# First-layer attention: keys projected once for two pairs of heads, and the units in another order

### What does this kernel compute?

```python
q = qkv[..., :Q_DIM].reshape(B, S, 32, 64).transpose(0, 2, 1, 3)
k = qkv[..., Q_DIM:Q_DIM + KV_DIM].reshape(B, S, 16, 64).transpose(0, 2, 1, 3)
v = qkv[..., Q_DIM + KV_DIM:].reshape(B, S, 16, 64).transpose(0, 2, 1, 3)
k = jnp.repeat(k, 2, axis=1)
v = jnp.repeat(v, 2, axis=1)
scores = jnp.einsum('bhqd,bhkd->bhqk', q, k) / 8 + slopes[:, None, None] * rel
attn = softmax(where(causal, scores, -inf))
x = x + einsum('bhqk,bhkd->bhqd', attn, v).reshape(B, S, Q_DIM) @ W_out
# then x + ffn, x + attention of 16 heads (second layer), x + mixture of experts
```

### What was edited?

In the first layer the units of two neighbouring pairs are interleaved: pair 0 and pair 1 of batch entry 0, then both of batch entry 1. The first unit of such two ("keyed") projects the keys of both pairs at once: the weights of two key heads lie side by side, and the result has the keys of the first pair in partitions 0 to 63 and those of the second in 64 to 127. ScalarE and VectorE copy each half of the partitions to the tile of its unit, in two instructions of 64 partitions each. Two transfers then copy each tile's filled half to its other half (high and low part together). The second unit projects only queries, in the first score area. Key tiles get one more buffer; the probability tiles are cut to the length they use, and the scratch of the norm goes to memory that is free at the time. The second layer keeps its order and its projections.

```diff
+    def place(self, u):
+        if self.shared:
+            return u // 4 * 2 + u % 2, u // 2 % 2
+        return u // 2, u % 2
+    def keyed(self, u):
+        return not self.shared or u % 2 == 0
+    def slot(self, u, m):
+        return m % 2 if self.keyed(u) else 0
...
+    def split_parts(self, u, m):
+        if m % 2 == 0 and self.shared:
+            return tuple((rows, *(x[rows] for x in self.split_of(u + j, m)))
+                         for j, rows in enumerate((slice(0, D), slice(D, P))))
+        return ((slice(0, P), *self.split_of(u, m)),)
...
-            for twice in range(2):
-                sp.dma_start(raw[:, 1, twice * D:(twice + 1) * D], self.w_k[:, p * D:(p + 1) * D]).then_inc(loaded, 16)
+        if self.shared:
+            if p % 2 == 0:
+                sp.dma_start(raw[:, 1, :], self.w_k[:, p * D:(p + 2) * D]).then_inc(loaded, 16)
...
+    def swap(self, sp, u, half):
+        sp.wait_ge(self.split_lo, self.split_count(u, 2 * half) + 1)
+        low, high = slice(0, D), slice(D, P)
+        first, second = (self.keys_of(u + j, half).bitcast(F32) for j in range(2))
+        sp.dma_start(first[high, :, :], first[low, :, :]).then_inc(self.swapped, 16)
+        sp.dma_start(second[low, :, :], second[high, :, :]).then_inc(self.swapped, 16)
...
             if t % 4 == 0:
                 wait(pe, self.split_lo, self.split_count(u, 1 if t == 0 else 3) + 1)
+                if self.shared:
+                    pe.wait_ge(self.swapped, self.swap_count(u, t // 4))
...
-            for pj in self.projected(s)[:1]:
+            for pj in self.projected(s, 0):
                 project(*pj)
             if (q := self.outed(s)) is not None:
                 out(q)
-            for pj in self.projected(s)[1:]:
+            for pj in self.projected(s, 1):
                 project(*pj)
...
             wait(act, self.projects, self.split_count(u, m) + 1)
-            nc.scalar.activation(self.split_of(u, m)[0][:], core.S[m % 2][:, 512:1024], ACT.Copy)\
-                .then_inc(self.split_hi, 1)
+            for rows, hi, lo in self.split_parts(u, m):
+                part = nc.scalar.activation(hi, core.S[self.slot(u, m)][rows, 512:1024], ACT.Copy)
+            part.then_inc(self.split_hi, 1)
...
-            hi, lo = self.split_of(u, m)
             wait(dve, self.split_hi, self.split_count(u, m) + 1)
-            nc.vector.tensor_tensor(lo[:], core.S[m % 2][:, 512:1024], hi[:].bitcast(F32), ALU.subtract)\
-                .then_inc(self.split_lo, 1)
+            for rows, hi, lo in self.split_parts(u, m):
+                part = nc.vector.tensor_tensor(lo, core.S[self.slot(u, m)][rows, 512:1024], hi.bitcast(F32),
+                                               ALU.subtract)
+            part.then_inc(self.split_lo, 1)
```

More of the change, by code:

```diff
@@ L84, in __init__ @@
         self.xn = [sb(f"xn{k}", [P, LANES, C]) for k in range(3)]
-        self.square_of = sb("square_of", [P, LANES, C])
+        self.square_of = None
         self.sum, self.neg_mean, self.squares = sb("sum", [P, NT]), sb("neg_mean", [P, NT]), sb("squares", [P, NT])
@@ L161, in square @@
             t = G % 4 * LANES + n
-            tile = self.core.nc.scalar.activation(self.square_of[:, n, :], self.core.x[:, t, :], ACT.Square,
+            tile = self.core.nc.scalar.activation(self.square_of[n], self.core.x[:, t, :], ACT.Square,
                                                   bias=self.neg_mean[:, t:t + 1], accum_out=self.squares[:, t:t + 1])
@@ L221, in __init__ @@
         self.alibi = slopes is not None
+        self.shared = nq == 2
         self.pairs = nq * KVH // 2
@@ L224, in __init__ @@
         self.n = self.units * QT
+        self.count_projections()
         def sem(n):
@@ L232, in __init__ @@
         self.hi_ready = sem("hi_ready")
+        self.swapped = sem("swapped")
         self.w_ready = sem("w_ready")
@@ L256, in loop_memory @@
         self.Qh0, self.Ql0 = ([sb(f"{n}{k}", [P, 512], F32R) for k in range(2)] for n in ("Qh0", "Ql0"))
-        self.Kh0, self.Kl0 = ([sb(f"{n}{k}", [P, 512], F32R) for k in range(2)] for n in ("Kh0", "Kl0"))
+        self.K0 = [sb(f"K0{k}", [P, 2, 512], F32R) for k in range(3 if self.shared else 2)]
+        self.K1 = [sb(f"K1{k}", [P, 2, 512], F32R) for k in range(2 if self.shared else 1)]
         self.Qh1, self.Ql1 = (sb(n, [P, 512], F32R) for n in ("Qh1", "Ql1"))
-        self.Kh1, self.Kl1 = (sb(n, [P, 512], F32R) for n in ("Kh1", "Kl1"))
-        self.prob = [[sb(f"prob{h}{i}", [P, SEQ]) for i in range(4)] for h in range(2)]
+        self.prob = [[sb(f"prob{h}{i}", [P, (5 + i) * P]) for i in range(4)] for h in range(2)]
         self.neg_max = sb("neg_max", [P, 2, 4])
@@ L265, in loop_memory, with last_unit, count_projections, projected @@
         self.o_sb = [sb(f"o_sb{i}", [P, 512]) for i in range(2)]
-    def projected(self, s):
+    def place(self, u):
+        if self.shared:
+            return u // 4 * 2 + u % 2, u // 2 % 2
+        return u // 2, u % 2
+    def last_unit(self, p):
+        return p // 2 * 4 + 2 + p % 2 if self.shared else 2 * p + 1
+    def keyed(self, u):
+        return not self.shared or u % 2 == 0
+    def slot(self, u, m):
+        return m % 2 if self.keyed(u) else 0
+    def count_projections(self):
+        self.split_index, self.split_before = {}, {}
+        last = {}
+        for u in range(self.units):
+            for m in range(4):
+                if m % 2 == 0 and not self.keyed(u):
+                    continue
+                r = self.split_index[u, m] = len(self.split_index)
+                self.split_before[u, m] = last.get(self.slot(u, m))
+                last[self.slot(u, m)] = r
+    def projected(self, s, slot):
         u, t = (s + 6) // QT, s % QT
@@ L274, in projected, with keys_of @@
             return ()
-        return ((u, 2), (u, 3)) if t == 0 else ((u, 0), (u, 1))
+        return tuple((u, m) for m in ((2, 3) if t == 0 else (0, 1))
+                     if (u, m) in self.split_index and self.slot(u, m) == slot)
     def split_count(self, u, m):
-        return 4 * u + m
-    def split_of(self, u, m):
[L281 to L285, removed]
+        return self.split_index[u, m]
+    def keys_of(self, u, half):
+        if half == 0:
+            return self.K0[u % (3 if self.shared else 2)]
+        return self.K1[u % 2 if self.shared else 0]
+    def split_of(self, u, m):
+        if m % 2 == 0:
+            k = self.keys_of(u, m // 2)
+            return k[:, 0, :], k[:, 1, :]
+        return (self.Qh0[u % 2][:], self.Ql0[u % 2][:]) if m == 1 else (self.Qh1[:], self.Ql1[:])
+    def split_parts(self, u, m):
[3 more added lines that the diff above has]
+        return ((slice(0, P), *self.split_of(u, m)),)
     def chunks(self, e):
@@ L356, in load @@
         sp.dma_start(raw[:, 0, :], self.w_q[:, p * P:(p + 1) * P]).then_inc(loaded, 16)
-        if self.nq == 2:
-            for twice in range(2):
-                sp.dma_start(raw[:, 1, twice * D:(twice + 1) * D], self.w_k[:, p * D:(p + 1) * D]).then_inc(loaded, 16)
+        if self.shared:
+            if p % 2 == 0:
+                sp.dma_start(raw[:, 1, :], self.w_k[:, p * D:(p + 2) * D]).then_inc(loaded, 16)
         else:
@@ L372, in load_out, with swap_count @@
         sp.dma_start(self.w_o[p % 2][:], self.w_out[p * P:(p + 1) * P, :]).then_inc(self.w_o_loaded[p % 2], 16)
-    def sync(self, sp):
+    def swap(self, sp, u, half):
[4 more added lines that the diff above has]
+        sp.dma_start(second[low, :, :], second[high, :, :]).then_inc(self.swapped, 16)
+    def swap_count(self, u, half):
+        return 32 * (u // 2 * 2 + half + 1)
+    def sync(self, sp):
+        if self.shared:
+            for u in range(0, self.units, 2):
+                for half in range(2):
+                    self.swap(sp, u, half)
+                if u % 4 == 0:
+                    for p in (u // 2, u // 2 + 1):
+                        if p >= 2:
+                            sp.wait_ge(self.filled, self.fill["out", 2 * self.last_unit(p - 2) + 1] + 1)
+                            self.load_out(sp, p)
+                    for p in (u // 2 + 2, u // 2 + 3):
+                        if p < self.pairs:
+                            sp.wait_ge(self.w_ready, p - 1)
+                            self.load(sp, p)
+            return
         for p in range(2, self.pairs):
@@ L377, in sync @@
             self.load(sp, p)
-            sp.wait_ge(self.filled, self.fill["out", 2 * BATCH * (p - 2) + 3] + 1)
+            sp.wait_ge(self.filled, self.fill["out", 2 * self.last_unit(p - 2) + 1] + 1)
             self.load_out(sp, p)
@@ L384, in pool_weights @@
         nc, k = self.core.nc, p % 2
-        pool.wait_ge(self.raw_loaded[k], 48 * (p // 2 + 1))
+        keyed = not self.shared or p % 2 == 0
+        pool.wait_ge(self.raw_loaded[k], (48 if not self.shared else 32 if keyed else 16) * (p // 2 + 1))
         if self.alibi:
@@ L392, in pool_weights @@
         if p >= 2:
```

(69 more changed lines are left out.)

### What did one profiled run look like?

How to read it: one execution, slowest core, us unless ns; L and a number is a source line. 1 busy time by engine, 2 the same in 40 slices (tenths; PEclk the granted TensorE clock), 3 DMA queues, 4 the chain that set the end, 5 groups by cost and what they waited for, 6 DMA issues and landing times. The chain is left out here.

```text
span 1429.0 us, 39320 instructions
## 1 busy us (share of the span) xinstructions
PE 1403.7 (98%) x14538; PEld 970.2 (68%) x14538; DVE 1119.4 (78%) x3001; ACT 1071.8 (75%) x2623; POOL 639.9 (45%) x924
## 2 busy tenths in 40 slices
PE   8999999999999999999999999998999999999997
PEld 7666766766666666766666666676667666666665
DVE  6777887887887887887887887767878878878885
ACT  5877777777777777777777777767777777777775
POOL 2344544544544544544444444443444445445443
PEclk9999999999999999999999999999999999999999
DMA  1000000000000000000000000100000000000001
GB/s 56 21 2 8 7 2 7 8 2 7 8 2 8 4 5 7 5 4 8 2 7 7 2 4 2 29 0 5 2 7 8 2 7 7 3 7 3 2 2 30
DMA packets 19581, 11.05 MB, mean 8 GB/s; under 512 B 7864, under 2 KB 19136, under 8 KB 19392
## 3 DMA queue, kind: packets, MB, share of 16 engines
q1 hardware_dynamic: 19392, 8.53, 2.2%
HBM read 7.48 MB, written 1.05 MB: 6 GB/s over the span
## 5 line engine op out<-in xcount | busy, mean ns | idle before, releaser
L407 POOL TENSOR_SCALAR a_prob<-a_prob,a_recip 128x128 f32<-128x128 f32 (+7 forms) x768 | 567.4, 752 | 699.8 <-DVE a_recip L688 698.8
L590 ACT ACTIVATE a_prob<-a_prob,a_neg_max 128x128 f32<-128x128 f32 (+7 forms) x768 | 595.2, 775 | 141.9 <-DVE a_neg_max L668 135.6
L668 DVE CUSTOM_DVE_ANT_0 a_prob<-scores,att_rel 128x128 f32<-128x128 f32 (+7 forms) x768 | 550.1, 754 | 119.7 <-PE scores L484 119.3
L528 PE MATMUL O<-a_PT,att_V 128*64 128x512 f32 (+3 forms) x2304 | 433.8, 498 | 0.0
L511 PEld LDWEIGHTS TP<-ident,a_prob 64*128 64x128 f32 x4040 | 249.2, 138 | 135.3 <-issue 127.7
L511 PE MATMUL TP<-ident,a_prob 64*128 64x64 f32 x4040 | 308.2, 230 | 1.0 <-POOL a_prob L407 0.7
L484 PE MATMUL scores<-a_Kh,a_Qh 64*128 64x512 f32 (+3 forms) x1152 | 287.2, 393 | 4.6 <-DVE a_Ql L656 2.8
L599 ACT ACTIVATE a_PT<-TP 128x128 f32<-128x128 f32 (+3 forms) x382 | 187.2, 490 | 104.6 <-PE TP L511 51.8
L484 PE MATMUL scores<-a_Kl,a_Qh 64*128 64x512 f32 (+3 forms) x1152 | 256.9, 345 | 0.0
L484 PE MATMUL scores<-a_Kh,a_Ql 64*128 64x512 f32 (+3 forms) x1152 | 251.8, 344 | 0.0
L528 PEld LDWEIGHTS O<-a_PT,att_V 128*64 128x64 f32 x2304 | 140.3, 136 | 161.4 <-issue 114.6
(11 more groups left out here) (125 smaller groups left out, 1603.8 us busy)
## 6 DMA issues: line engine op xcount, KB each, us to landing
x<-L_attn_inputs SPq DMA_DIRECT2D x4, 256.0 KB, 4.5
att_raw<-L_attn_W_qkv SPq DMA_DIRECT2D x16, 64.0 KB, 2.6
att_raw<-L_attn_W_qkv SPq DMA_DIRECT2D x32, 32.0 KB, 1.9
att_w_o<-L_attn_W_out SPq DMA_DIRECT2D x16, 64.0 KB, 2.1
out<-x SPq DMA_DIRECT2D x1, 1024.0 KB, 5.1
a_wv<-L_attn_W_qkv SPq DMA_DIRECT2D x1, 512.0 KB, 5.2
a_wv<-L_attn_Wv SPq DMA_DIRECT2D x1, 512.0 KB, 3.6
att_raw<-L_attn_Wq SPq DMA_DIRECT2D x8, 64.0 KB, 2.0
```

The source lines that it names most:

```text
L407: nc.gpsimd.tensor_scalar(p, p, self.recip[:, h, e % 4:e % 4 + 1], 0.0, ALU.mult, ALU.add)\
L528: mm = nc.tensor.matmul(core.O[h * D:(h + 1) * D, lo:512], self.V[:, b * QT + k, j * D:(j + 1) * D], self.PT[g][:, h, k, lo:512], start=(k ...
L590: nc.scalar.activation(p[:, 0:nk], p[:, 0:nk], ACT.Exp, bias=self.neg_max[:, h, e % 4:e % 4 + 1], scale=-1.0, accum_out=self.row_sum[:, h, ...
L668: nc.vector.tensor_tensor_reduce(out=self.prob[h][s % 4][:, 0:nk], in0=core.S[h][:, 0:nk], in1=self.rel[:, SEQ - nk:SEQ], scale=-slope / 8 ...
```

### How fast was the old version?

| | before |
|---|---|
| median of 3 runs | 1430.23 us (1430.1 to 1431.82) |
| profiled execution | 1430.9 us, span 1429.0 us |
| PE (TensorE matmul) busy | 1403.7 us, 98% |
| DVE (VectorE) busy | 1119.4 us, 78% |
| ACT (ScalarE) busy | 1071.8 us, 75% |
| POOL (GpSimd) busy | 639.9 us, 45% |
| granted TensorE clock, mean | 0.998 of full speed |
| 16 DMA engines | mean 8 GB/s |

### What was expected?

TensorE was taken to bound the first layer; 25.6 - 12.8 - 1 - 5 gave about 7 us gained, or about 13 with half the keyed delay absorbed. Forecast: 11 us gained, 1419 us, range 1409 to 1430.

### What happened to the run time?

New time over old: 1.0100, so slower.

The changed kernel takes 1445.84 us (1444.99 to 1446.63, 4 runs) against 1431.03 us (4 runs) for the kernel before, a ratio of 1.0100 with a 95% interval of 1.0088 to 1.0112: 14.8 us slower. The forecast was 1419 us.

What follows compares the result with a forecast made beforehand.

Steps and rivals of the forecast that it cites:

- The saving: First layer, TensorE: 32 projections of 0.80 us removed, 25.6 us; units without keys gain their 1.6 us nearly whole.
- The delay in keyed units: Second ScalarE copy and VectorE subtraction at each key projection lose 0.8 us per keyed unit, 16 times: 12.8 us.
- the slack: Keyed unit, VectorE's maximum ending about 419.24 to scores starting 419.91: 0.67 us against about 1.26 us of added work.
- The small loss expected at the other key projection: Keyed unit, second key projection: 0.2 us lost to the extra copy and subtraction, after 0.6 at the first.
- The start: Start of the layer: uncovered 256 KB transfer (4.5 us) behind the second copy and subtraction adds about 5 us, once.
- The transfers within the loop: Within the loop, transfers have several steps to land and cost nothing.
- the sum: Whole kernel: 25.6 - 12.8 - 1 - 5, about 7 us gained with pessimistic delays; about 13 if half the keyed delay is absorbed.
- The strongest way to the other side: Keyed units: scores held up 1.26 us twice each, 40 us against 25.6, ending near 1445 us; slower given 0.14.

### Why was the prediction wrong?

The main cause of the measured 14.8 us: in every keyed unit the two copies of 64 partitions on ScalarE and the two such subtractions on VectorE, in place of one each, hold the first score area 1.1 us longer, and TensorE's transposes into that area wait for it. With one copy and one subtraction of 128 partitions in their place (the keys of one head in each pair are then the neighbour's) the kernel took 1425.9 us and not 1445.8. To that come 8 us at the start of the layer, and a saving that was less than half of what was forecast.

**The saving was mis-sized: 25.6 us forecast, 10.5 there over the 15 pairs of units behind the start.** The forecast was that the units without keys gain 1.6 us each, since TensorE was busy for 12.93 of 12.93 us in the first half of a unit and its chain of waits was almost empty. Two things were wrong.

- The two saved projections lie in different units: one at step 0 of the unit without keys, the other at step 2 of the keyed unit before it.
- A busy TensorE was taken for the bound. Of the one at step 2, 0.70 us came out once the bunched copies were gone (3.83 to 3.13). Of the one at step 0, nothing: step 0 shrank by 0.7 us and step 1 grew by as much. The path there runs from the projection in the first place (ahead of the output product) through the output product, VectorE's addition, the reciprocal and GpSimd's 2.2 us of division to the transposes. The key projection left the first place, but the change put the query projection there; what went was the work in the second place, behind the output product and off that path. With the query projection of step 0 put back behind the output product, in the kernel with one copy and one subtraction and without the wait at the start, the unit took 26.46 us and not 26.99, and the kernel 1411.6 and not 1419.0 us.

This could have been read from the trace of before: the division ended at 419.59 us and the transposes that need it started at 419.64, beside a TensorE that looked full. The Trainium skill, Perfetto Trace Analysis, section Identifying the Most-Contended Engine, warns that the matmul busy share is not a good measure of how close a kernel is to its roofline, because pipelined instructions look smaller in the trace. Here it misled too, but the other way, by looking too large: TensorE was busy for all of a stretch from which a projection of 0.80 us was taken without gain (a unit without keys took 27.00 us before, 27.02 after).

**The delay in keyed units was mis-sized: 0.8 us forecast, 1.12 measured** (27.43 against 26.31 us with one copy and subtraction), 16.8 us over the 15 keyed units behind the start; the forecast had 12.8 for 16. The mechanism was the one named, a second copy and subtraction in the nearly full half. But the slack was taken at the wrong place: not the maximum ahead of the scores of step 2, with 0.67 us (those scores came behind the transposes that waited for the division), but the transposes of step 1 into the first score area. Before, the subtraction ended at 417.85 us and they started at 418.06, a slack of 0.21 us. The small loss expected at the other key projection did not come (step 2 of a unit without keys stayed at 3.83).

**The start was mis-sized: 5 us forecast, 8.0 measured.** The wait for the transfer was foreseen (the first scores start 4.6 us later); that TensorE's clock falls to half while it idles, and that the first unit then takes 3.3 us longer, was put at nothing. In the kernel with one copy and one subtraction, leaving out that wait took the time from 1425.9 to 1419.0 us, with the clock at full speed; the wait and the lower clock went together, and no run separates them.

**The transfers within the loop**, forecast to cost nothing: TensorE waited for one of the 64 alone, the first, and the kernel of 1411.6 us has them all. No run took them out.

In the terms of the sum, with the first two units counted in the start: 10.5 - 16.8 - 8.0 = -14.3 us; the span of the profiled executions grew by 14.2, the median by 14.8. The strongest way to the other side was said to end near 1445 us "with the start", but its own terms (40 against 25.6, and 5 for the start) add up to about 1450. It had the bunching at over twice its size beside the full saving; that its figure is the measured one is luck.

### What carries over to other kernels?

Before work is taken from a busy engine, look for the nearest waits that would become tight (here an area of PSUM that another engine frees 0.2 us ahead, and a chain through three other engines) and ask whether the removed piece lies before or behind the point where that chain starts. One instruction of 128 partitions split into two of 64 took twice the time here on ScalarE (1.19 against 0.59 us) and VectorE (1.39 against 0.67), and it counts where a buffer is held, not only in the busy time. A transfer put into a path without cover cost its landing (4.6 us here) and, with TensorE's clock at its lower level behind it, 3.3 us of the work that followed.

### What did the runs show of the hardware?

A copy and a subtraction of 64x512 elements took as long as those of 128x512 (about 0.60 and 0.69 us each). After 6.38 us of waiting TensorE's granted clock was 0.52 over the next 10 us; after 4.03 us in another run it was 0.68 over the next 10.6; after a wait of 1.41 us it stayed at 1.00. The Trainium skill, TensorE: Matmul & The Clock Gate, section Part 1: The HAM clock gate, describes a clock that is set by how busy the engine has lately been, with a lower level of half speed; these three stretches agree with that. A transfer of 256 KB within SBUF took a median of 3.7 us to land.
